# Two attention and expert layers on one core: tokens 8p to 8p+7 in partition p, and another order of work at the attention layers' ends

### What is the reference?

```python
x = x + gat0(layernorm(x), adj, W, a)          # dense attention, masked by adj > 0, softmax, elu
x = x + ffn0(layernorm(x), gamma, beta, ...)   # top 2 of 8 experts per token, hidden 256
x = x + gat1(layernorm(x), adj, W, a)          # 8 heads, mask, leaky relu, softmax
x = x + ffn1(layernorm(x), ...)                # top 2 of 8 experts per token, hidden 512
# expert layer: out[n] = sum over the 2 chosen e of weight * (gelu(xe @ W1[e] + b1[e]) @ W2[e] + b2[e])
```

### What does the change do?

Token 8p+t of a batch is now in partition p, tile t: x, adj, the expert results and the output are loaded and stored with "(p t)" in place of "(t p)", the token numbers follow, and the transposes of adj read every eighth column. At the last batch and behind it, both attention phases call the router's steps in another order on GpSimd, VectorE, ScalarE and (in part) TensorE. In attention 1 the places of a batch are computed at head 1 in place of head 3, and half of the scatters of its first rows come ahead of the combination of the heads, half between it and the addition.

```diff
-        pool.iota(idi[:, :, :], pattern=[[1, 2], [2 * P, NT]], base=0, channel_multiplier=2).then_inc(s_c, 1)
+        pool.iota(idi[:, :, :], pattern=[[1, 2], [2, NT]], base=0, channel_multiplier=2 * NT).then_inc(s_c, 1)
...
-                sp.dma_start(yb[:, b % 2, :, :, :], y_d[b * N:(b + 1) * N, :, :].rearrange("(t p) k d -> p t k d", p=P)).then_inc(s_yl[b % 2], 16)
+                sp.dma_start(yb[:, b % 2, :, :, :], y_d[b * N:(b + 1) * N, :, :].rearrange("(p t) k d -> p t k d", t=NT)).then_inc(s_yl[b % 2], 16)
...
-    x_v = x_dram.rearrange("b (t p) d -> p (b t) d", p=P)
-    adj_v = adj.rearrange("b (t p) j -> b t p j", p=P)
+    x_v = x_dram.rearrange("b (p t) d -> p b t d", t=NT)
+    adj_v = adj.rearrange("b (p t) j -> b t p j", t=NT)
...
@@ attention 0, GpSimd
                 if b == END:
-                    for t in range(4, NT):
-                        pair(q, t)
+                    pair(q, 4)
+                    pair(q, 5)
+                    R.pool_roots(pool, B - 1)
+                    pair(q, 6)
                     R.pool_gate(pool, B - 2)
-                    R.pool_roots(pool, B - 1)
+                    pair(q, 7)
                     R.pool_scatter(pool, B - 2, 0)
-                    R.pool_scatter(pool, B - 2, 1, 0, 2)
                     R.pool_gate(pool, B - 1)
-                    R.pool_scatter(pool, B - 2, 1, 2)
+                    R.pool_scatter(pool, B - 2, 1)
...
@@ attention 0, VectorE
                     update(b - 1, 1 - s)
-                    R.dve_choose(dve, B - 2)
                     update_negative(b - 1)
                     dve.wait_ge(s_up, 2 * B)
                     R.dve_statistics(dve, B - 1)
+                    R.dve_choose(dve, B - 2)
+                    R.dve_shift(dve, B - 1)
                     R.dve_place(dve, B - 2)
-                    R.dve_shift(dve, B - 1)
...
+                if b == LAST:
+                    update(b - 1, 1 - s)
+                    R.dve_choose(dve, r)
+                    update_negative(b - 1)
+                    R.dve_place(dve, r)
+                    dve.wait_ge(s_up, 2 * b)
+                    R.dve_statistics(dve, b - 1)
+                    finish(b, s, 0)
+                    finish(b, s, 1)
+                    R.dve_shift(dve, b - 1)
+                    return
...
@@ attention 0, TensorE (ScalarE's prefix likewise; its scaling comes ahead of the router's normalisation)
-                    ins = pe.transpose(adjT[t % 2][:, j, :], clip[:, t, j * P:(j + 1) * P], identb[:, :])
+                    ins = pe.transpose(adjT[t % 2][:, j, :], clip[:, t, :].rearrange("p (q j) -> p j q", j=NT)[:, j, :], identb[:, :])
...
-                    if t == 4 and r >= 0:
+                    if t == (6 if b == LAST else 4) and r >= 0:
                         R.pe_prefix(pe, r)
...
@@ attention 1, GpSimd
+                if q >= 0:
+                    R.pool_gate(pool, q)
                 if 0 <= r < B:
                     R.pool_roots(pool, r)
                 if b == LAST:
                     R.pool_roots(pool, B - 3)
-                if q >= 0:
-                    R.pool_gate(pool, q)
+                if q >= 0 and b < END:
+                    R.pool_scatter(pool, q, 0, 0, 4)
                 if done and not ends(b):
                     combine(pool, b - 1, 1 - s)
+                if q >= 0 and b < END:
+                    R.pool_scatter(pool, q, 0, 4)
                 if done and not ends(b):
                     add(pool, b - 1)
                 if q >= 0:
-                    R.pool_scatter(pool, q, 0)
-                    if b == LAST:
-                        R.pool_roots(pool, B - 2)
-                        R.pool_gate(pool, B - 3)
                     R.pool_scatter(pool, q, 1)
                 if b == LAST:
+                    R.pool_roots(pool, B - 2)
+                    R.pool_gate(pool, B - 3)
                     R.pool_scatter(pool, B - 3, 0)
                 if b == END:
                     R.pool_scatter(pool, B - 3, 1)
+                    R.pool_roots(pool, B - 1)
                     R.pool_gate(pool, B - 2)
-                    R.pool_roots(pool, B - 1)
...
@@ attention 1, VectorE, behind the last head
                     combine(dve, b - 1, 1 - s)
-                    R.dve_choose(dve, B - 2)
                     dve.wait_ge(s_sum, b)
                     dve.reciprocal(rden[:, :, :, :], t1[:, :, :, HD:C]).then_inc(s_rden, 1)
                     add(dve, b - 1)
                     dve.wait_ge(s_x, B)
                     R.dve_statistics(dve, B - 1)
+                    R.dve_choose(dve, B - 2)
+                    R.dve_shift(dve, B - 1)
                     R.dve_place(dve, B - 2)
-                    R.dve_shift(dve, B - 1)
...
-                    if h == 3 and q >= 0:
+                    if h == 1 and q >= 0:
                         R.dve_place(dve, q)
```

More of the change, by code:

```diff
@@ L459, in _ @@
                 wait(sp, s_add, 2 * (b - 1))
-                sp.dma_start(yb[:, b % 2, :, :, :], y_d[b * N:(b + 1) * N, :, :].rearrange("(t p) k d -> p t k d", p=P)).then_inc(s_yl[b % 2], 16)
+                sp.dma_start(yb[:, b % 2, :, :, :], y_d[b * N:(b + 1) * N, :, :].rearrange("(p t) k d -> p t k d", t=NT)).then_inc(s_yl[b % 2], 16)
                 if b:
                     sp.wait_ge(s_add, 2 * b)
-                    sp.dma_start(K["out"][:, (b - 1) * NT:b * NT, :], x_sb[:, (b - 1) * NT:b * NT, :]).then_inc(s_out, 16)
+                    sp.dma_start(K["out"][:, b - 1, :, :], x_sb[:, (b - 1) * NT:b * NT, :]).then_inc(s_out, 16)
             if last:
                 sp.wait_ge(s_add, 2 * B)
-                sp.dma_start(K["out"][:, (B - 1) * NT:B * NT, :], x_sb[:, (B - 1) * NT:B * NT, :]).then_inc(s_out, 16)
+                sp.dma_start(K["out"][:, B - 1, :, :], x_sb[:, (B - 1) * NT:B * NT, :]).then_inc(s_out, 16)
                 sp.wait_ge(s_out, 16 * B)
@@ L668, in load @@
                     sp.dma_start(raw[:, t, :], adj_v[bass.ds(c, 1), t, :, :].rearrange("o p j -> (o p) j")).then_inc(s_raw[t], 16)
-            sp.dma_start(x_sb[:, 0:NT, :], x_v[:, 0:NT, :]).then_inc(s_x0, 16)
+            sp.dma_start(x_sb[:, 0:NT, :], x_v[:, 0, :, :]).then_inc(s_x0, 16)
             sp.dma_start(Wext[:, 0:D], W).then_inc(s_w, 16)
@@ L674, in _ @@
             load(0)
-            sp.dma_start(x_sb[:, NT:B * NT, :], x_v[:, NT:B * NT, :]).then_inc(s_xr, 16)
+            sp.dma_start(x_sb[:, NT:B * NT, :].rearrange("p (b t) d -> p b t d", t=NT), x_v[:, 1:B, :, :]).then_inc(s_xr, 16)
             R.sp_setup(sp)
@@ L1064, in step @@
                 if b == END:
-                    R.act_normalise(act, B - 2)
                     scale(b - 1, 1 - s, 1)
                     scale(b - 1, 1 - s, 2)
+                    R.act_normalise(act, B - 2)
                     R.act_evacuate(act, B - 2, 0)
                     R.act_evacuate(act, B - 2, 1)
+                    negative(b)
                     R.act_logits(act, B - 2)
-                    negative(b)
                     R.act_copy(act, B - 2)
@@ L1094, in step @@
                         R.act_normalise(act, r)
+                    if t == 1 and b == LAST:
+                        scale(b - 1, 1 - s, 2)
                     if t == 1 and r >= 0:
@@ L1097, in step @@
                         R.act_evacuate(act, r, 1)
-                    if t == 1 and done:
+                    if t == 1 and done and b < LAST:
                         scale(b - 1, 1 - s, 2)
@@ L1509, in step @@
                             R.dve_shift(dve, B - 2)
-                        if h == 7:
+                        if h == 6:
                             R.dve_place(dve, B - 3)
@@ L1607, in step @@
                             R.pe_logits(pe, B - 3)
-                        if h == 6:
+                        if h == 5:
                             R.pe_prefix(pe, B - 3)
@@ L1735, in build @@
         K["tab"] = keep("tab", [P, 2, NB], I32)
-        K["out"] = out.rearrange("b (t p) d -> p (b t) d", p=P)
+        K["out"] = out.rearrange("b (p t) d -> p b t d", t=NT)
         K["rmax"] = bass.bass_isa.ReduceOp.max
```

### What did one profiled run look like?

One profiled execution on the slowest core, in us unless ns is written; L12 is line 12 of the kernel. 1 busy time (PEld: TensorE's weight loads), 2 busy tenths in 40 slices (PEclk: granted clock), 3 DMA queues, 4 the chain that ended last, 5 costly groups with the idle time before them and its releaser, 6 DMA issues. The chain is left out here.

```text
span 1678.7 us, 31285 instructions
## 1 busy us (share of the span) xinstructions
PE 1105.0 (66%) x11083; PEld 1012.2 (60%) x11083; DVE 1103.6 (66%) x2450; ACT 1045.5 (62%) x1456; POOL 882.8 (53%) x694
## 2 busy tenths in 40 slices
PE   3687777751677780246777767776764079999960
PEld 2677776741566670136677666676764069999960
DVE  5698888762344440977989999999995223333424
ACT  5576666621555550079999999999972056666630
POOL 1013555577377775310321487776778626666660
PEclk9888789875799995568899888897886579999985
DMA  7653433113555542811222232322211355555528
GB/s 235 240 183 134 145 135 135 54 43 111 155 170 159 157 143 64 238 65 65 94 89 74 76 121 76 104 90 97 89 55 48 113 167 163 167 168 168 163 68 269
DMA packets 166122, 213.69 MB, mean 127 GB/s; under 512 B 29812, under 2 KB 121102, under 8 KB 164944
## 3 DMA queue, kind: packets, MB, share of 16 engines
q1 hardware_dynamic: 147792, 175.99, 33.7%
q0 software_dynamic: 18176, 35.72, 6.2%
HBM read 156.71 MB, written 58.56 MB: 128 GB/s over the span
## 5 line engine op out<-in xcount | busy, mean ns | idle before, releaser
L474 POOL DMA_INDIRECT y_dram<-f_ys,f_Xb x312 | 337.3, 1081 | 183.1 <-DVE f_ys L495 99.9
L1631 ACT ACTIVATE g_near<-g_s_row,g_steep 128x1024 fp8e4<-128x1024 f32 x400 | 420.8, 1138 | 16.0 <-issue 15.9
L185 POOL DMA_INDIRECT xs_dram<-r_row,r_pos x256 | 321.7, 1257 | 128.4 <-issue 80.3
L1575 PE MATMUL g_bp<-g_G,g_near 128*128 128x102 bf16 x4096 | 238.1, 229 | 150.7 <-DVE g_near L1441 150.5
L1575 PEld LDWEIGHTS g_bp<-g_G,g_near 128*128 128x128 fp8e4 x4096 | 230.2, 110 | 163.3 <-issue 163.0
L541 PEld LDWEIGHTS f_ops<-f_w,f_g 128*128 128x128 f32 x1872 | 243.4, 194 | 14.3
L541 PE MATMUL f_ops<-f_w,f_g 128*128 128x128 f32 x1872 | 250.3, 278 | 0.0
L577 ACT ACTIVATE f_g<-f_hps,f_ex 128x512 f32<-128x512 f32 x234 | 160.9, 688 | 97.8 <-PE f_hps L533 97.2
L917 PE MATMUL attout<-V,Pt 128*128 128x129 f32 x1024 | 153.9, 313 | 27.1 <-DVE Pt L756 27.1
L917 PEld LDWEIGHTS attout<-V,Pt 128*128 128x128 f32 x1024 | 144.9, 226 | 28.3 <-DVE Pt L756 28.3
L1441 DVE TENSOR_TENSOR g_near<-g_near,g_mask 128x2048 uint32<-128x2048 uint32 x64 | 154.5, 2414 | 5.9 <-ACT g_near L1631 3.2
(11 more groups left out here) (237 smaller groups left out, 2095.6 us busy)
## 6 DMA issues: line engine op xcount, KB each, us to landing
raw<-in_adj SPq DMA_DIRECT2D x64, 512.0 KB, 7.2
g_s_row<-rows_dram SPq DMA_DIRECT2D x64, 512.0 KB, 3.7
f_Xb<-xs_dram SPq DMA_DIRECT2D x78, 288.0 KB, 3.2
f_w<-in_L_ffn_W SPq DMA_DIRECT2D x78, 256.0 KB
f_w<-in_L_ffn_W SPq DMA_DIRECT2D x78, 128.0 KB
mask_dram<-mask SPq DMA_DIRECT2D x16, 512.0 KB, 3.7
g_near<-y_dram SPq DMA_DIRECT2D x8, 1024.0 KB, 7.5
g_mask<-mask_dram SPq DMA_DIRECT2D x8, 1024.0 KB, 5.8
```

What stands on the lines that cost most here:

```text
L185: pool.indirect_dma_start(rows_d, bass.IndirectOffsetOnAxis(ap=pos[:, c % 2, k, t:t + 1], axis=0), row[:, c % RB, k, t, :], None, bounds_c ...
L474: pool.indirect_dma_start(y_d.rearrange("n k d -> (n k) d"), bass.IndirectOffsetOnAxis(ap=Xb[:, i % XB, r, D:D + 1].bitcast(U32), axis=0), ...
L1575: ins = pe.matmul(bp[h % 2][:, t // 4, (t % 4) * 6 * C:(t % 4 + 1) * 6 * C], near[:, k % 3, j, t * P:(t + 1) * P], G[:, s, j, h, :, :], st ...
L1631: ins = act.activation(near[:, k % 3, j, :], s_row[:, k % 3, :], ACT.Relu, scale=STEEP, bias=steep[:, s, j, h:h + 1], saturate=False)
```

### How fast was the old version?

| what | value |
|---|---|
| median of 3 runs | 1684.23 us (1681.26 to 1691.15) |
| the profiled execution: its own time | 1680.77 us |
| its span | 1678.7 us |
| granted clock, mean | 0.826 of full speed |
| busy: TensorE, weight load | 1105.0 us (66%), 1012.2 us (60%) |
| busy: VectorE | 1103.6 us (66%) |
| busy: ScalarE | 1045.5 us (62%) |
| busy: GpSimd | 882.8 us (53%) |
| DMA | 213.69 MB, 166122 packets: 29812 under 512 B, 121102 under 2 KB, 164944 under 8 KB |

### Faster or slower?

Run time went up by 0.98%.

The changed kernel takes 1699.35 us (median of 10 runs, 1694.60 to 1703.18) against 1681.97 us before; the ratio is 1.0098, with a 95% interval of 1.0078 to 1.0118. It is slower by 1%, some 16.5 us.

What follows compares the result with a forecast made beforehand. No single bound was named: DMA loads held the start and tail, VectorE soon bounded attention 1's beginning. Terms 7 + 9 + 4 + 3 - 4 + 1 = 20 us less gave 1664 us, range 1645 to 1682.

Steps and rivals of the forecast that it cites:

- 4 us lost over five steps: Attention 1's steps: the combination ends later and VectorE waits for it in each step; 4 us lost over five steps.
- The wait that was forecast: Attention 1: VectorE waits for the later-ending combination of the heads in each step, part of the 4 us lost.
- The last batch: Attention 1's last batch: VectorE waits for the combination twice, counted within the 4 us lost over five steps.
- The end of attention 1: Attention 1's last chain: shorter with the logits wait (4.09 us) and choice out of the last addition's way; 3 us gained.
- The long pieces: Loads and stores in longer DMA pieces: 7 us at the start, 9 at the end, 4 where attention 1 begins.
- At the start: Load of x beyond batch 0: about 10 us in place of 20 at the higher queue rate, 7 us counted.
- At the end: Expert results after the last block: loads fall from about 7 to 8 us to about 5.5; four rounds give 9 us.
- Attention 1's first masking: Start of attention 1, with the same expert-result loads: 4 us gained, VectorE's adds and statistics soon bounding it.
- Attention 0's new order: End of attention 0: GpSimd is busy with scatters throughout, whatever their order; 1 us gained.
- The strided transposes: Transposes of adj, now reading with a stride: expected to cost the same.
- The way to slower that I named: VectorE waits 5 us in each of five attention 1 steps, transposes 10 more, long pieces only 15: 1700 us; slower 0.08.

### Why was the prediction wrong?

I forecast 1664 us and 20 us less; the kernel became 16.5 us slower. The step that failed is the price of the new order inside attention 1, "4 us lost over five steps", a step being the time from VectorE's first masking of a batch to its first masking of the next. The traces have 22.0 us in the steps of batches 3 to 6, of which 20.0 in three of them.

**The main cause.** In the steps of batches 3 to 5 four scatters now stand ahead of GpSimd's combination of the heads. It starts about 20.8 us into the step in place of 11.6, and falls on VectorE's eight normalisations of the next x, which take 11.0 us in place of 2.7; ScalarE then waits 10.1 us for TensorE in place of 1.7. The step grows from 68.3 to 75.0 us. With the scatters of batches 3 to 6 put back behind the addition and nothing else, the kernel took 1687.6 us, 12.6 us less by the ratios (1.0098 to 1.0023), and these normalisations fell back to 2.1 to 2.5 us. With the scatters as changed and the normalisations issued earlier in the step, they took 2.1 us where the combination no longer met them, and 10.1 us in a batch where it now did; but the kernel's time stayed (1700.2 us), since the combination then met a comparison (5.50 us in place of 0.74) and a masking (4.01 in place of 2.29) instead. So it is shown that the scatters ahead of the combination cost these 12.6 us and that the combination lengthens what it falls on; how much of the 12.6 us goes through the normalisations alone no run separates.

**The wait that was forecast, and the one that came.** The forecast had VectorE wait for the combination's result in each step. In the steps of batches 3 to 5 it never did: the result is there before VectorE asks for it; at batch 6 it waited 1.26 us. What costs is that the two run at once. The timeline before had a warning that the forecast did not price: in the step of batch 4 a comparison of two instructions took 5.20 us under the combination and 1.41 us elsewhere. In the changed kernel the first of the eight normalisations took 5.06 us, through two GpSimd instructions, the next two 2.18 and 2.64 us, through one each, and each of the three ended within 0.1 us of the end of a GpSimd instruction; the other five, behind the combination, took about 0.3 us each. So short instructions in a row fare badly: each can lose a whole GpSimd instruction. The Trainium skill, page "SBUF — State Buffer", section "Who interferes with whom", says that GpSimd's SBUF ports are VectorE's second pair, that a VectorE instruction contends for them when it has two SBUF inputs or runs in a 2-port mode, that the one who issues first holds them for the whole instruction, and that reductions on VectorE do not contend. The traces agree: a masking on VectorE, with two SBUF inputs, went from 2.29 to 4.01 us when it began under the combination; where a masking began 0.13 us ahead of a GpSimd instruction (1016.72 and 1016.85 us in the kernel before), it kept its 2.27 us and GpSimd's took 4.50 us in place of 2.5; and VectorE's reduction, whose input is in PSUM, stays at 0.99 to 1.00 us under the combination. In which mode the normalisations run the profile does not show; that they share the same cause is argued from how they end.

**The places at head 1** I had not priced. (The places are the positions of a batch's tokens in the sorted rows; VectorE computes them in a row of small operations.) In the changed kernel they are over before the combination starts. With the scatters put back alone they lie under it, and their small operations take up to 2.33 us in place of 0.17; moved back to head 3 as well, the kernel took 1683.5 us, 2.7 us less by the ratios, with overlapping intervals.

**The last batch** was forecast to make VectorE wait twice, and it does (7.38 and 5.26 us): it is 7.8 us longer from its first to its last masking. **The end of attention 1** behind it is 7.6 us shorter, where I had 3 us. Together they give nothing. With the token order, attention 0's new order and the new order behind attention 1's last head, and all else as before, the kernel's ratio to before was 0.9964, as with the token order alone (0.9961): VectorE was ready earlier and waited 8.41 us for GpSimd, which worked off its queue of scatters. So the shorter end only made up for the longer last batch ahead of it. Undoing the last batch's split alone does not pay either: from the kernel with the scatters of batches 3 to 6 put back it cost 7.2 us more. The roots of batch 6 stand behind 16 scatters, which all follow the addition then, and VectorE waits 11.9 us for them.

**The long pieces** were right in sign and too large in size. With the token order alone the kernel took 1677.2 us, 6.6 us less (ratio 0.9961), where I had 7 + 9 + 4 = 20 us.

- At the start I misread a row. The 181 GB/s that I took for the rate of the x load is the mean of a 20 us window, in which the DMA stands nearly still from 30 to 36 us (1 to 17 GB/s); under the load, in slices of 1.9 us, it moved 287 to 293 GB/s, and with the long pieces just over 400. From issue to landing the load took 22.4 us before and 19.4 us with the token order alone: 3 us less, not 10. ScalarE resumed 0.7 to 3.0 us earlier in the seven traces with the long pieces, its wait being 13.95 to 16.89 us in place of 16.99, not 7 us shorter. By the last scatter of attention 0 nothing is left of it (425.2 us with the token order alone, 424.7 before).
- At the end, with the token order alone, loads of results fell from 6.7 to 8.4 us to 4.8 to 7.6 us, and the stretch from 44.2 to 38.8 us: 5.4 us, not 9. Over the seven traces with the long pieces it was 38.8 to 44.3 us, 40.7 on average, so 3.5 us is nearer to what they give.
- Attention 1's first masking came no earlier by more than 1 us in the stretch that begins with the loads; there I had 4, though VectorE's adds and statistics were expected to bound it soon.

**Attention 0's new order**, where I had 1 us gained, shows no gain: the six traces with it have the last scatter of attention 0 at 426.3 to 428.7 us, the one with the long pieces and the old order at 425.2 us.

**The strided transposes** I expected to cost the same. Their weight loads take 151 ns in place of 107, 44.6 us in all in place of 38.3. That this is what takes back the gain of the start is argued, not tried.

The way to slower that I named had 5 us in each of five steps from VectorE's waits. The place was right, the mechanism was not, and it was given too small a chance.

The differences between neighbouring runs, by ratios: token order -6.6 us; order behind the last head and in attention 0 together about +0.5; last batch's new order with the gate ahead of the roots +7.2; places at head 1 +2.7; scatters ahead of the combination in batches 3 to 6 +12.6. As each run differs from the next by these parts, their sum is the whole change by construction and proves nothing by itself; +0.5 and +2.7 are within the intervals. Of the +7.2 us the traces show 4.4 us in the steps of batches 3 to 6, where the gate ahead of the roots is the only difference, and 0.7 us less in the last batch and the end together; the rest lies in stretches whose instructions are the same.

### What carries over to other kernels?

Before moving work on GpSimd, look on VectorE's timeline at what runs where GpSimd's instructions will land: the same eight small operations cost 2.7 or 11.0 us by this alone, and neither engine shows a wait for it, only longer instructions. A long queue behind the last head (GpSimd scattered almost without a gap for some 80 us here) makes the chain ahead of it nearly worthless to shorten; count the queue first. Before using a window's mean rate as that of a transfer, see whether the queue stood still in it. And price long DMA pieces by the stretch that ends last on them, not by the ratio of two rates: an expected 20 us were 6.6 us.

### What did the runs show of the hardware?

- A VectorE instruction that begins under GpSimd's arithmetic can be held to the end of a GpSimd instruction, however small it is: operations on 128x8 elements took 2.33, 2.30 and 1.84 us in place of 0.17 us, while others of the same row, begun at the change from one GpSimd instruction to the next, kept 0.16 to 0.21 us. The profile books this as busy time.
- It goes both ways: a GpSimd addition on 128x1088 elements that began 0.13 us behind a masking on VectorE took 4.50 us in place of 2.5.
- Weight loads of 128x128 bfloat16 whose columns are 16 bytes apart took 151 ns, contiguous ones 107 ns (512 of each).
- In the tail's best slices of 1.0 to 1.1 us the DMA moved 466 GB/s with the long pieces (the token order alone) and 388 GB/s with the short ones (before). The tail as a whole, some 12 MB, took 38.8 and 44.2 us, and the chain that ended last spent 54% and 68% of it in loads: each round still waits for a load's whole time.
- Loads of x in pieces of 512 B moved 287 to 293 GB/s, in pieces of 4 KB 401 to 419 GB/s (slices of 1.9 us at the start, before and with the token order alone).
